# Expert products of an adaLN block: 512 columns of one half batch instead of 256 columns of both halves

## The edit

A part c no longer holds two experts for both halves, but four experts for one half: parts 0 and 1 are the half t = 0, parts 2 and 3 the half t = 1. Each of the three products of a part runs over 512 columns once, instead of over 256 columns twice. VectorE's four adds of a part now all go to the same `acc` half, and each waits for the add just before it; before, they alternated between the halves, and each waited for the add two before it.

```diff
+    HE = NE // 2
...
-                for e in range(EC):
-                    for t in range(NT):
-                        j = NT * (EC * c + e) + t
-                        if j < NT:
-                            dve.wait_ge(acc_init, b + 1)
-                        else:
-                            dve.wait_ge(acc_step, STEPS * b + j - NT + 1)
-                        v.scalar_tensor_tensor(acc[:, q, t, :], bank[:, (t * EC + e) * C:(t * EC + e + 1) * C],
-                                               mask[:, q, t, 0, EC * c + e:EC * c + e + 1].bitcast(F32), acc[:, q, t, :],
-                                               ALU.mult, ALU.add).then_inc(acc_step, 1)
+
+                t, first = c // 2, (c % 2) * HE
+                for e in range(HE):
+                    if first + e == 0:
+                        dve.wait_ge(acc_init, b + 1)
+                    else:
+                        dve.wait_ge(acc_step, STEPS * b + NE * t + first + e)
+                    v.scalar_tensor_tensor(acc[:, q, t, :], bank[:, e * C:(e + 1) * C],
+                                           mask[:, q, t, 0, first + e:first + e + 1].bitcast(F32), acc[:, q, t, :],
+                                           ALU.mult, ALU.add).then_inc(acc_step, 1)
...
-                for t in range(NT):
-                    dst = f_bank(b, c)[:, t * EC * C:(t + 1) * EC * C]
-                    hi, lo = h2_hi[:, b % 2, t * P:(t + 1) * P], h2_lo[:, b % 2, t * P:(t + 1) * P]
-                    es = slice(c * EC * C, (c + 1) * EC * C)
-                    pe.matmul(dst, hi, we_hi[:, es], start=True, stop=False)
-                    pe.matmul(dst, lo, we_hi[:, es], start=False, stop=False)
-                    i = pe.matmul(dst, hi, we_lo[:, es], start=False, stop=True)
-                i.then_inc(f_ps, 1)
+                t, es = c // 2, slice((c % 2) * HE * C, (c % 2 + 1) * HE * C)
+                hi, lo = h2_hi[:, b % 2, t * P:(t + 1) * P], h2_lo[:, b % 2, t * P:(t + 1) * P]
+                pe.matmul(f_bank(b, c), hi, we_hi[:, es], start=True, stop=False)
+                pe.matmul(f_bank(b, c), lo, we_hi[:, es], start=False, stop=False)
+                pe.matmul(f_bank(b, c), hi, we_lo[:, es], start=False, stop=True).then_inc(f_ps, 1)
```

## The program it belongs to

```python
h = layernorm(x) * (1 + ca) + sa
x = x + ga * attention(h)            # exp(-sigma * dist2) in place of a softmax
h = layernorm(x) * (1 + cb) + sb
gamma = softmax(h @ w_router.T + b_router)
_, ids = top_k(gamma, 2)
mask = (ids[..., None] == arange(8)).any(axis=-2)
y_all = einsum('btd,eod->bteo', h, w_experts) + b_experts
x = x + gb * einsum('bte,bteo->bto', mask, y_all)
```

## Baseline

| what | value |
|---|---|
| time before, median of 3 (lowest to highest) | 255.04 us (253.88 to 258.14) |
| time of the profiled execution | 254.84 us |
| its span | 253.0 us |
| mean granted TensorE clock, share of full | 0.972 |
| TensorE matmul busy | 225.6 us (89%) |
| VectorE busy | 178.5 us (71%) |
| ScalarE busy | 159.9 us (63%) |
| GpSimd busy | 138.6 us (55%) |
| adds into `acc` (L520), mean of one | 343 ns |
| chain that ended last, share of TensorE | 75% |
| chain that ended last, share of VectorE | 9% |

### Profiler output for the unedited kernel

One profiled execution on the slowest core, in us unless ns is written; L12 is line 12 of the kernel. 1 busy time (PEld: TensorE's weight loads), 2 busy tenths in 40 slices (PEclk: granted clock), 3 DMA queues, 4 the chain that ended last, 5 costly groups with the idle time before them and its releaser, 6 DMA issues.

```text
span 253.0 us, 6436 instructions
## 1 busy us (share of the span) xinstructions
PE 225.6 (89%) x2426; PEld 158.0 (62%) x2426; DVE 178.5 (71%) x623; ACT 159.9 (63%) x218; POOL 138.6 (55%) x200
## 2 busy tenths in 40 slices
PE   7879849799999999999999999999999998985550
PEld 7546416466767676767676767777777775654450
DVE  5437503668787878787878787878787778587644
ACT  2804835777777777777777777777777776850010
POOL 3522715573757585757575757575757562233102
PEclk9999967999999999999999999999999999999796
DMA  5232941322233222323222333232323231000000
GB/s 182 82 135 72 266 155 45 124 103 71 105 83 107 85 107 82 105 85 111 83 106 84 109 80 107 84 109 80 108 82 112 82 110 67 13 23 0 21 21 22
DMA packets 20929, 22.82 MB, mean 90 GB/s; under 512 B 1882, under 2 KB 18722, under 8 KB 20898
## 3 DMA queue, kind: packets, MB, share of 16 engines
q1 hardware_dynamic: 20898, 22.41, 26.9%
HBM read 6.65 MB, written 2.12 MB: 35 GB/s over the span
## 4 chain that ended last, share of the span: by engine, by line
PE 75%; DVE 9%; DMA 7%; ACT 3%; issue 2%; SPq 2%; POOL 1%; POOLq 0%; DVEq 0%; ACTq 0%
PE att_ps L688 22%; PE scores L671 10%; PE qkv_ps L697 6%; PE ffn_ps L778 6%; DMA st<-norm_parts 5%; PE ffn_ps L779 4%; PE ffn_ps L780 4%; PE mid_ps L732 4%; PE qkv_ps L703 3%; PE mid_ps L744 3%; DVE acc L520 3%; PE qkv_ps L712 3%; DMA wqkv_sb<-in_L_attn_Wqkv_dram 2%; DVE x2n L527 2%; PE mid_ps L761 1%
## 5 line engine op out<-in xcount | busy, mean ns | idle before, releaser
L389 ACT ACTIVATE probs<-scores 128x1024 f32<-128x1024 f32 x128 | 125.3, 1020 | 39.9 <-PE scores L671 39.9
L688 PE MATMUL att_ps<-probs,vpad 128*32 128x256 f32 x1024 | 69.4, 389 | 0.0
L520 DVE SCALAR_TENSOR_TENSOR acc<-ffn_ps,mask,acc 128x128 f32<-128x128 f32 x228 | 64.0, 343 | 6.6 <-ACT acc L415 3.4
L315 POOL TENSOR_TENSOR ve<-stats,eps 128x2 f32<-128x2 f32 x32 | 6.2, 194 | 72.5 <-DVE stats L507 72.4
L671 PE MATMUL scores<-st 32*128 32x256 f32 x512 | 37.7, 334 | 7.1 <-DMA st<-norm_parts 6.2
L778 PE MATMUL ffn_ps<-we_hi,h_hi 128*128 128x256 f32 x114 | 38.2, 335 | 2.7 <-DVE h_lo L596 2.3
L688 PEld LDWEIGHTS att_ps<-probs,vpad 128*32 128x32 f32 x1024 | 26.9, 110 | 20.1 <-issue 0.9
L671 PEld LDWEIGHTS scores<-st 32*128 32x128 f32 x512 | 23.5, 187 | 16.5 <-DMA st<-norm_parts 7.1
L779 PE MATMUL ffn_ps<-we_hi,h_lo 128*128 128x256 f32 x114 | 31.8, 279 | 0.0
L780 PE MATMUL ffn_ps<-we_lo,h_hi 128*128 128x256 f32 x114 | 31.7, 278 | 0.0
L335 POOL TENSOR_TENSOR sq<-qkf 128x512 f32<-128x512 f32 x15 | 18.9, 1263 | 19.6 <-DVE qkf L546 19.6
(11 more groups left out here) (116 smaller groups left out, 348.3 us busy)
## 6 DMA issues: line engine op xcount, KB each, us to landing
st<-hl SPq DMA_DIRECT2D x48, 256.0 KB
rb_all<-rb_rows SPq DMA_DIRECT2D x16, 192.0 KB, 3.2
out_dram<-x_all SPq DMA_DIRECT2D x16, 128.0 KB, 3.1
x_all<-in_L_attn_x_dram SPq DMA_DIRECT2D x1, 1408.0 KB, 8.1
st<-norm_parts SPq DMA_DIRECT2D x32, 32.0 KB
we_sb<-in_L_ffn_w_experts_dram SPq DMA_DIRECT2D x1, 512.0 KB, 5.4
w_mod_sb<-in_L_wmod_dram SPq DMA_DIRECT2D x1, 384.0 KB, 3.5
x_all<-in_L_attn_x_dram SPq DMA_DIRECT2D x1, 384.0 KB, 3.2
```

The source lines that it names most:

```text
L389: nc.scalar.activation(probs[:, g, 2 * half:2 * half + 2, :], scores[:, 2 * half:2 * half + 2, :], ACT.Exp, scale=two_sigma).then_inc((exp ...
L520: v.scalar_tensor_tensor(acc[:, q, t, :], bank[:, (t * EC + e) * C:(t * EC + e + 1) * C], mask[:, q, t, 0, EC * c + e:EC * c + e + 1].bitc ...
L688: i = pe.matmul(att_ps[r * ROWS:(r + 1) * ROWS, 0:T], heads[:, g * ROWS:(g + 1) * ROWS], probs[:, g, r, t * T:(t + 1) * T], start=(g == 0 ...
```

## On the chip

Change in run time: +1.6%.

The changed kernel takes 260.02 us (median of 10 runs, 256.43 to 261.45), the kernel before 255.36 us (median of 10, 253.23 to 258.14). The ratio is 1.0164, with a 95% interval from 1.0111 to 1.0218: slower by about 4.2 us. The ratio leaves out the runs that took over 1.5% longer than the fastest of their kernel, and the profiled execution after is one of these. The profiled execution after took 260.34 us, its span is 258.5 us (before: 254.84 and 253.0).

The account below looks back on a forecast made before the run. TensorE was taken to set the pace in the middle steps, with VectorE's last adds bare at the end. 255 us plus 2.3, with little from the middle, gave 257.5 us, range 252 to 264.

Parts of the forecast that it names:

- An add in a chain: VectorE's adds: each must end before the next, so one takes 0.37 us and a part 1.5 us, 0.38 more.
- The last sixteen: End of the kernel, last batch's adds until GpSimd takes over: bare on the path, 16 times 0.11, 1.8 us more.
- the whole sum: Whole kernel: 255 plus 2.3 us, from the adds at the end, with little from the middle.
- The adds of the batch before: End of the kernel, the batch ahead of the last: its chained adds add some 0.5 us.
- The gain of the products: TensorE, middle steps: 512 columns start about 0.213 us apart, saving 0.25 us a batch, about 4 us in all.
- The waits in the middle: Middle steps: TensorE often waits for st and for part 2's adds, an estimated 0.2 to 0.5 us a batch.
- the norms' preparation: VectorE, middle steps: norm_hi, with only 0.21 us idle ahead of it, slips by some 0.2 to 0.3 us.
- the forecast for the middle: Middle steps: waits eat the products' gain, so the middle comes out between 3 us shorter and 3 us longer.

## Afterwards

### Why the prediction came out as it did

**The cause.** The change put the four adds of a part on one accumulator, and so each add waits for the one before. With the old products and the adds chained, the kernel took 259.38 us, 1.0203 times the kernel before (1.0111 to 1.0294). With the new products and the adds kept independent (odd experts sent to an accumulator of their own, which is left out of the result), it took 254.73 us, ratio 1.0033. With the chain in the last two batches alone it took 259.44 us, in the other fourteen alone 256.13. So the slowdown comes from the lost overlap of VectorE's adds, above all where they lie bare on the path at the end. What the traces show of it directly is 3.1 us: the sixteen last adds take 6.23 us instead of 4.38, the eight ahead of the last batch's operands hold these up for 3.04 us instead of 2.33, and some 0.5 us are lost in the middle, where TensorE waits for chained adds.

**Direction and end: right.** The prediction said 257.5 us with a range from 252 to 264, slower in the middle of it, because the last adds lie bare. It was 260.02, a ratio of 1.0164 (1.0111 to 1.0218). An add in a chain was put at 0.37 us, and takes 6.23 / 16 = 0.39. The last sixteen were put at 1.8 us more, and cost 1.85. The 2.3 us of the whole sum were short of the measured 4.2.

**The adds of the batch before: a little under-sized.** They were put at 0.5 us, and cost 0.7. The path runs through both of that batch's last two parts, one right behind the other on VectorE: their eight adds take 3.12 us together, and the last batch's operands stand behind them. In the kernel before, the first of the two parts was finished while TensorE still made the second (VectorE idled 0.15 us between them), so that only four adds stood bare.

**The gain of the products: wrong.** Twelve products of 512 columns were to save 0.25 us a batch, on the assumption that a long product goes at its 512 columns over 2.4 GHz, 0.213 us, without the 0.01 us that a short one takes above its own 0.107. Long products start 0.235 us apart, twice 0.117. At this clock the pace goes with the columns, and there was nothing to save. The Trainium skill, "TensorE: Matmul & The Clock Gate", section "Wait — 56ns, not 53.3ns?", puts the time between starts at the columns over 2.4 GHz plus about 2.5 ns; by that, twelve products fewer would save an estimated 12 times 2.5 ns, or 0.03 us a batch. The trace here does not agree: by that section a start would follow after an estimated 0.109 and 0.216 us, and it measured 0.117 and 0.235.

**The waits in the middle: there, but far over-sized.** TensorE was to wait 0.2 to 0.5 us a batch for the adds of a batch's third part and for the copy of the norms. Its weight loads do wait for the adds, 14 times between 60 and 205 us, but this delays its products in three of twelve steps alone, by some 0.3, 0.1 and 0.1 us: 0.04 us a batch. For the copy it loses nothing. VectorE's 1.5 us of added time went into its 2.2 us of idle time per step; the norms' preparation slipped by 0.16 us, and the copy came in time. The gain and the waits, both put far too high, nearly cancelled, so that the forecast for the middle, near zero, came out by luck.

**What was not in the sum: the clock.** In the profile before, TensorE was back at 2.4 GHz for the last batch's products after an idle stretch of 2.30 us; after the change the stretch was 3.02 us and it stayed at 1.2, and the products took 5.29 us instead of 2.93. But in two kernels with independent adds at the end (the new products with two accumulators, and the old ones with the chain in the first fourteen batches alone) the stretch was 2.30 us too, and the products took 5.29 us all the same. So the 2.4 us are not put down to the change, nor is the 0.4 us of a router that ran at 1.2 GHz after and at 2.4 before. Medians differ by 4.7 us and the ratio gives 4.2, against 3.1 us that the chain explains; the interval of the ratio begins at 1.0111, or 2.8 us, so that 3.1 is within it. Whether the chain makes the low clock at the end more frequent, and so adds the last microsecond, stays open. The mean granted clock of whole runs points that way, 0.944 in 20 runs of the three kernels with chained adds at the end and 0.951 in 39 runs of the three without, but single runs of either kind lie between 0.926 and 0.978, and the figure counts time in which TensorE idles.

### What to carry to other kernels

Before a loop order is changed for one engine, look at what order it gave another: short adds on VectorE overlap as long as each waits only for the one two before it, as with two accumulators in turn; with one accumulator each waits for the last. No run here shows a complete kernel with long products and two accumulators: the one that ran leaves out the addition of the two at the end. What such a loss costs is read at the two ends of the kernel, not in the middle: a step with 2.2 us of idle time took 1.5 us more at a cost of 0.04 us, while sixteen bare adds cost in full. Whether TensorE waits is looked up for its weight loads too, since these can wait while a matmul still runs. And a gain from fewer, longer matmuls has to be read from two lengths that the trace has, not from one length and a nominal clock.

### What the runs showed of the hardware

Independent VectorE adds of 128 columns, each 0.34 us long, start 0.26 us apart; a wait on the one just before makes it 0.39 us, whether or not the data depend on it (the kernel with chained waits over two alternating accumulators had the same 1.51 us for four). The Trainium skill, "VectorE: DVE Perf Modes", section "The DRAIN you can't avoid", reports that eight copies took as long with a semaphore after each as with one after the last. The same section says that an operation which is not held starts before the one ahead has left the pipe. These runs agree with the second for this operation, with starts 0.26 us apart at 0.34 us each, and for it the semaphore is not free: with the wait one add further back, four take 1.12 us instead of 1.51.

TensorE's fp32r products ran at 0.117 us per 256 columns and 0.235 per 512 at the granted clock 1.00, and at 0.213 and 0.427 at 0.50. So the lower level was 1.8 times as slow, not twice: 0.213 us is 256 columns at 1.2 GHz, and 0.117 is longer than 256 columns at 2.4 (0.107).

The granted clock at the end differed between executions with like work ahead of it: after an idle stretch of 2.30 us the last products took 2.93 us in one kernel and 5.29 in two others, and a router that began 5.4 us after the same projection took 0.61 us in one and 1.02 in another.
